# Odd attention steps in two parts: maxima written into PSUM by ScalarE, score products on row halves, denominators from two halves

### What does this kernel compute?

```python
x = x + _L0_attn_ref(_layernorm(x), ...)          # chunked memory layer, 16 heads of 8
x = x + _L0_ffn_ref(_layernorm(x), ...)           # 8 experts, top 2
x = x + _L1_attn_ref(_layernorm(x), Wq, bq, Wk, bk, Wv, bv, Wo, bo)
x = x + _L1_ffn_ref(_layernorm(x), ...)           # 128 -> 512 -> 128, relu

def _L1_attn_ref(x, Wq, bq, Wk, bk, Wv, bv, Wo, bo):      # x: 1 x 2048 x 128
    q = (x @ Wq + bq).reshape(B, S, 16, 64)
    k = x @ Wk + bk                                       # one head of keys, 64
    v = x @ Wv + bv                                       # and of values, 64
    scores = einsum('bshd,btd->bhst', q, k) / sqrt(64)
    w = softmax(scores, axis=-1)
    out = einsum('bhst,btd->bshd', w, v).reshape(B, S, 1024)
    return out @ Wo + bo
```

### What does the change do?

The odd steps (j = 1, 3, 5, 7) no longer have their maxima in a row of the matmul. The maxima leave m16 by a transfer to DRAM and come back twice: as row 64 of qlm for the even steps, and as minus_max, the same row on all 128 partitions. ScalarE writes it, times 64, into banks 2 and 3 ahead of each odd step, and the matmuls add onto it: two over 128 rows, then two over 64 rows, of which the second uses copies of the keys and the low query on partitions 64 to 127. The transposes are gone; the queries of max_pair are taken with stride 4, so that m16's order fits the plain row. The fold is gone; denominators takes both halves of acc, eight matmuls in place of four. max_pair and the reductions run two pairs further ahead, add_denominators and denominators come later in the head, and VectorE's list is reordered. The scratch tensor work moves into a scope that later tensors share.

```diff
@@ SyncE @@
+            def double_low(turn, c):
+                sp.wait_ge(ql_ready, turn * HEADS + c + 1)
+                sp.dma_start(qlow[DK:2 * DK, c % RING, :], qlm[0:DK, c % RING, :]).then_inc(low_doubled[c % 2], 16)
...
             def head(turn, c):
                 if c % 2 == 0 and follow(turn, c) > 1:
                     double_query(turn, c + 2)
                     double_query(turn, c + 3)
+                    double_low(turn, c + 2)
+                    double_low(turn, c + 3)
+                if follow(turn, c):
+                    place_max(turn, c + 1)
...
+            def place_max(turn, c):
+                sp.wait_ge(rowmax_ready, turn * HEADS + c + 1)
+                sp.dma_start(maxima.rearrange("o (p t) -> (o p) t", t=TPB), m16[:, :]).then_inc(max_out, 16)
+                sp.wait_ge(max_out, turn * (16 * HEADS) + 16 * (c + 1))
+                sp.dma_start(minus_max[:, c % 2, :], maxima[0, :].partition_broadcast(P)).then_inc(minus_in[c % 2], 16)
+                sp.dma_start(qlm[DK:DK + 1, c % RING, :], maxima).then_inc(max_in[c % 2], 16)
...
+            for b in range(NB):
+                cols = slice(BT * b, BT * (b + 1))
+                sp.wait_ge(kh_ready, b + 1)
+                sp.dma_start(khigh[DK:2 * DK, cols], khl[0:DK, cols]).then_inc(khigh_in, 16)
+            place_max(0, 0)
@@ GpSimd @@
-            def fold(turn, c):
-                pool.wait_ge(pool_acc, turn * (HEADS * ADDS) + (c + 1) * ADDS)
-                nc.gpsimd.tensor_tensor(acc[:, c % 2, 0, :], acc[:, c % 2, 0, :], acc[:, c % 2, 1, :],
-                                        ALU.add).then_inc(folded, 1)
@@ ScalarE @@
-            def place_max(turn, c):
-                act.wait_ge(tr_ready, turn * HEADS + c + 1)
-                nc.scalar.activation(qlm[DK:DK + 1, c % RING, :], small16[DK:DK + 1, 0:BT],
-                                     ACT.Copy).then_inc(t2_ready, 1)
...
+            def place_max(turn, c, j):
+                if j == 1:
+                    act.wait_ge(minus_in[c % 2], turn * (8 * HEADS) + 16 * (c // 2 + 1))
+                if j > 1 or c > 0:
+                    act.wait_ge(p_ready, turn * (HEADS * STEPS) + c * STEPS + j - 1)
+                nc.scalar.activation(ps[:, 2:4, :], minus_max[:, c % 2, :].unsqueeze(1).broadcast_to([P, 2, BT]),
+                                     ACT.Copy, scale=MSPLIT).then_inc(placed, 1)
...
+                place_max(turn, c, 3)
                 if c % 2 == 0 and after > 1:
                     save_query(turn, c + 2)
                     save_query(turn, c + 3)
@@ -626,14 +657,16 @@
                     save_output(turn, c - 1)
                 exp_step(turn, c, 2)
                 exp_step(turn, c, 3)
+                place_max(turn, c, 5)
                 exp_step(turn, c, 4)
                 exp_step(turn, c, 5)
+                place_max(turn, c, 7)
                 if c >= GROUP and c % GROUP == 6:
                     save_outT(group)
                 exp_step(turn, c, 6)
                 exp_step(turn, c, 7)
                 if after:
-                    place_max(turn, c + 1)
+                    place_max(turn, c + 1, 1)
@@ VectorE @@
                 parity = (c // GROUP - 1) % 2
                 if after == 0:
-                    dve.wait_ge(wo_added, ALL // GROUP - 2)
+                    dve.wait_ge(wo_added, ALL // GROUP - 2 + FREE["wo_added"])
                     for b in range(NB - 1):
                         row_stats(4, b)
                 if after:
-                    pair_max(turn, c + 1, 2)
+                    pair_max(turn, c + 1, 4)
+                    pair_max(turn, c + 1, 5)
+                if c > 0:
+                    add_output(turn, c - 1)
+                if after:
+                    pair_max(turn, c + 1, 6)
                 if c % 2 == 0 and after > 1:
                     low_query(turn, c + 2)
                     low_query(turn, c + 3)
                 if after:
-                    pair_max(turn, c + 1, 3)
-                if c > 0:
-                    add_output(turn, c - 1)
-                if after:
-                    pair_max(turn, c + 1, 4)
-                    pair_max(turn, c + 1, 5)
-                if c > 0:
-                    add_denominators(turn, c - 1)
-                if after:
-                    pair_max(turn, c + 1, 6)
+                    pair_max(turn, c + 1, 7)
+                    row_max(turn, c + 1)
+                if after > 1:
+                    pair_max(turn, c + 2, 0)
                 if c >= GROUP and 2 <= i < 2 + PAIRS:
                     normalise_pair(earlier_group, parity, i - 2)
                 if c >= GROUP and i == GROUP - 1:
                     add_group(earlier_group, parity, turn + (c // GROUP - 1) // 2)
-                if after:
-                    pair_max(turn, c + 1, 7)
-                    row_max(turn, c + 1)
+                if after > 1:
+                    pair_max(turn, c + 2, 1)
+                if after > 1:
+                    pair_max(turn, c + 2, 2)
+                if c > 0:
+                    add_denominators(turn, c - 1)
+                if after > 1:
+                    pair_max(turn, c + 2, 3)
                 if c >= GROUP and i == 0:
                     invert(earlier_group)
-                if after > 1:
-                    pair_max(turn, c + 2, 0)
-                    pair_max(turn, c + 2, 1)
                 if after == 0:
                     for b in range(NB - 1):
                         normalise(4, b)
@@ -998,6 +1034,8 @@
             low_keys(2)
             pair_max(0, 1, 1)
             low_keys(3)
+            pair_max(0, 1, 2)
+            pair_max(0, 1, 3)
             dve.wait_ge(bo_added, 1)
             attention(dve, head)
@@ TensorE @@
                     last = mm(ps[:, OB, t * DK:(t + 1) * DK], tile(8 * n + t), wv[:, :], start=True, stop=True)
                 last.then_inc(vp_psum, 1)
+            def key_tiles(j):
+                return [slice((2 * j + a) * P, (2 * j + a + 1) * P) for a in range(2)]
             def scores(turn, c, j):
-                keys = [slice((2 * j + a) * P, (2 * j + a + 1) * P) for a in range(2)]
                 slot = c % RING
-                if c == 0 and j % 2 == 0:
+                if c == 0:
                     pe.wait_ge(kl_ready, j // 2 + 1)
                     pe.wait_ge(klm_ones, j // 2 + 2)
+                if j >= 2 or c > 0:
+                    pe.wait_ge(p_ready, turn * (HEADS * STEPS) + c * STEPS + j - 1)
+                for a, keys in enumerate(key_tiles(j)):
+                    mm(bank(a), khl[:, keys], qhh[:, slot, :], start=True, stop=False)
+                    if j == 0 and a == 0:
+                        pe.wait_ge(ql_ready, turn * HEADS + c + 1)
+                        pe.wait_ge(max_in[c % 2], turn * (8 * HEADS) + 16 * (c // 2 + 1))
+                    last = mm(bank(a), kh1[:, keys], qlm[:, slot, :], start=False, stop=True)
+                last.then_inc(st_ready, 1)
+            def scores_high(turn, c, j):
                 if c == 0 and j == 1:
                     pe.wait_ge(kl_ready, NB)
-                if j >= 2 or c > 0:
-                    pe.wait_ge(p_ready, turn * (HEADS * STEPS) + c * STEPS + j - 1)
-                for a in range(2):
-                    dst = bank(2 * (j % 2) + a)
-                    mm(dst, khl[:, keys[a]], qhh[:, slot, :], start=True, stop=False)
-                    if j == 0 and a == 0:
-                        pe.wait_ge(ql_ready, turn * HEADS + c + 1)
-                        pe.wait_ge(t2_ready, turn * HEADS + c + 1)
-                    last = mm(dst, kh1[:, keys[a]], qlm[:, slot, :], start=False, stop=True)
-                last.then_inc(st_ready, 1)
+                pe.wait_ge(placed, turn * (HEADS * QUADS) + c * QUADS + j // 2 + 1)
+                for a, keys in enumerate(key_tiles(j)):
+                    mm(bank(2 + a), khl[:, keys], qhh[:, c % RING, :], start=False, stop=False, skip_group_check=True)
+            def scores_low(turn, c, j):
+                slot = c % RING
+                if j == 1:
+                    pe.wait_ge(low_doubled[c % 2], turn * (8 * HEADS) + 16 * (c // 2 + 1))
+                if c == 0:
+                    pe.wait_ge(khigh_in, 16 * NB)
+                keys = key_tiles(j)
+                mm(bank(2), kh1[0:DK, keys[0]], qlm[0:DK, slot, :], start=False, stop=True, skip_group_check=True)
+                mm(bank(3), khigh[DK:2 * DK, keys[1]], qlow[DK:2 * DK, slot, :], start=False, stop=True,
+                   skip_group_check=True).then_inc(st_ready, 1)
             def max_pair(turn, c, i, at=None):
@@ -1238,20 +1298,12 @@
                 if at is None:
                     at = MX
                     pe.wait_ge(mx_free, turn * (HEADS * MPAIRS) + c * MPAIRS + i)
-                rows = slice((i // 2) * P, (i // 2 + 1) * P)
                 for a in range(2):
                     half = slice(DK * a, DK * (a + 1))
                     m = 2 * (i % 2) + a
```

(130 more changed lines are left out.)

### What did one profiled run look like?

How to read it: one execution, slowest core, us unless ns; L and a number is a source line. 1 busy time by engine, 2 the same in 40 slices (tenths; PEclk the granted TensorE clock), 3 DMA queues, 4 the chain that set the end, 5 groups by cost and what they waited for, 6 DMA issues and landing times.

```text
span 1770.1 us, 28602 instructions
## 1 busy us (share of the span) xinstructions
PE 1663.2 (94%) x10104; PEld 740.8 (42%) x10104; DVE 1115.0 (63%) x1612; ACT 729.6 (41%) x951; POOL 1338.9 (76%) x698
## 2 busy tenths in 40 slices
PE   4899988998899999999999999999999999999987
PEld 2798875665233333333333333333333333333335
DVE  6993555556566667566655666666567566666661
ACT  4000113334355545454445445444455454454432
POOL 5885223111599999899988998998899899899990
PEclk8999997999699999999999999999999999999999
DMA  2111100000000010010001000100100010010001
GB/s 77 36 24 28 39 21 27 19 27 3 4 4 4 7 28 4 4 28 4 4 5 29 7 4 4 28 4 4 30 4 6 4 28 4 4 28 4 4 1 48
DMA packets 37501, 28.22 MB, mean 16 GB/s; under 512 B 17392, under 2 KB 31984, under 8 KB 37360
## 3 DMA queue, kind: packets, MB, share of 16 engines
q1 hardware_dynamic: 36928, 26.17, 5.9%
q10 hardware_dynamic: 432, 0.21, 0.1%
HBM read 17.85 MB, written 4.33 MB: 13 GB/s over the span
## 4 chain that ended last, share of the span: by engine, by line
PE 74%; DVE 15%; issue 7%; POOL 2%; ACT 1%; DMA 0%; DVEq 0%; SPq 0%; POOLq 0%; ACTq 0%
PE ps L1265 21%; PE ps L1227 11%; PE ps L1231 10%; PE ps L1245 8%; DVE cmax L894 5%; PE ps L1165 3%; PE ps L1119 2%; PE ps L1063 2%; DVE qlm L907 2%; DVE osum L935 2%; PE ps L1281 2%; PE ps L1295 2%; PE ps L1172 1%; PE ps L1273 1%; PE ps L1174 1%
## 5 line engine op out<-in xcount | busy, mean ns | idle before, releaser
L481 POOL TENSOR_TENSOR acc<-acc,pr 128x1024 f32<-128x1024 f32 x384 | 911.4, 2373 | 105.9 <-ACT pr L603 77.5
L894 DVE TENSOR_REDUCE cmax<-ps 128x1 f32<-128x1024 f32 x512 | 626.0, 1223 | 450.8 <-PE ps L1245 448.8
L603 ACT ACTIVATE pr<-ps 128x1024 f32<-128x1024 f32 x512 | 496.8, 1021 | 569.2 <-PE ps L1231 569.2
L1265 PE MATMUL ps<-pr,vt 128*64 128x512 f32 x2048 | 497.0, 605 | 12.5 <-DVE osum L915 12.5
L1227 PE MATMUL ps<-qhh,khl 128*128 128x512 f16 x1024 | 394.2, 385 | 5.7 <-issue 5.2
L1231 PE MATMUL ps<-qlm,kh 65*128 65x512 f16 x1024 | 392.4, 383 | 0.0
L1265 PEld LDWEIGHTS ps<-pr,vt 128*64 128x64 f32 x2048 | 129.7, 136 | 213.0 <-issue 176.4
L1245 PE MATMUL ps<-khh,qhh 64*128 64x512 f16 x1024 | 201.5, 390 | 18.0 <-DVE cmax L894 17.3
L1245 PEld LDWEIGHTS ps<-khh,qhh 64*128 64x128 f16 x1024 | 49.6, 93 | 309.8 <-DVE cmax L894 174.9
L1227 PEld LDWEIGHTS ps<-qhh,khl 128*128 128x128 f16 x1024 | 100.4, 98 | 159.7 <-issue 66.8
L481 POOL TENSOR_TENSOR acc<-pr 128x1024 f32<-128x1024 f32 x64 | 150.2, 2346 | 8.0 <-ACT pr L603 8.0
(11 more groups left out here) (166 smaller groups left out, 1720.3 us busy)
## 6 DMA issues: line engine op xcount, KB each, us to landing
share<-inverses SPq DMA_DIRECT2D x16, 512.0 KB, 6.4
qhh<-qhh SPq DMA_DIRECT2D x64, 64.0 KB, 1.9
scratch<-ukk SPq DMA_DIRECT2D x32, 96.0 KB, 1.9
sub<-scratch SPq DMA_DIRECT2D x64, 48.0 KB, 1.9
ew<-in_ew SPq DMA_DIRECT2D x24, 128.0 KB, 2.2
x<-in_x SPq DMA_DIRECT2D x4, 256.0 KB, 5.4
out<-x SPq DMA_DIRECT2D x4, 256.0 KB, 2.3
wq<-in_wq SPq DMA_DIRECT2D x1, 512.0 KB, 5.0
```

Source lines behind the costliest of these rows:

```text
L481: nc.gpsimd.tensor_tensor(acc[:, c % 2, :, :], first, pr[:, j, :, :], ALU.add).then_inc(pool_acc, 1)
L603: nc.scalar.activation(pr[:, j, :, :], ps[:, 2 * (j % 2):2 * (j % 2) + 2, :], ACT.Exp).then_inc(p_ready, 1)
L894: V.tensor_reduce(cmax[:, c % 2, i // 2, i % 2:i % 2 + 1], ps[:, at:at + 2, :].rearrange("p b c -> p (b c)"), AX.X, ALU.max).then_inc(mx_f ...
L1265: last = mm(ps[DK * a:DK * (a + 1), OB, :], vt[:, t, :], pr[:, t // 2, a, :], start=(t < 2), stop=(t >= KT - 2))
```

### How fast was the old version?

| | before |
|---|---|
| median of 3 runs | 1770.85 us (1768.38 to 1772.97) |
| the profiled execution, own time and span | 1772.03 us, 1770.1 us |
| PE busy in the span | 1663.2 us (94%) |
| POOL busy | 1338.9 us (76%) |
| DVE busy | 1115.0 us (63%) |
| ACT busy | 729.6 us (41%) |
| ACT exponential of a step (L603), 512 times | 1021 ns each |
| POOL sum of probabilities (L481, 384 and 64 times) | 2373 and 2346 ns each |
| POOL fold (L486), 64 times | 1273 ns each |
| 800 to 1400 us: PE, POOL, DVE, ACT busy | 583.01, 538.92, 382.72, 291.22 us |
| copy of a query by the DMA queue, issue to landing | 1.9 us |

### What was predicted before the run?

TensorE's own list was taken to bound the attention; 41 + 20 - 16 - 4 + 1 - 4 = 38 us saved gave 1733 us, range 1712 to 1768, with chances of faster 0.84, the same 0.07, slower 0.09.

### What happened to the run time?

New time over old: 0.993, so faster.

The kernel takes 1758.72 us after the change (median of 4 runs, 1757.23 to 1759.65) against 1771.32 us before (4 runs): a ratio of 0.993, interval 0.9913 to 0.9947. It is faster by 12.6 us, where 38 us were forecast. The profiled execution has a span of 1757.0 us.

A forecast was written before the change was run, and what follows sets the result against it.

The forecast's parts named there:

- What bounds the attention: Sixteen-head attention, over two thirds of the span: TensorE sets the time, busy 583 of 600 us, so its own list plus new waits counts.
- VectorE's new order: Heads that normalise: VectorE's reordered list still makes TensorE wait a little, 4 us added.
- The odd step: Odd steps with the maxima's pair: 1.29 us falls to 1.17 or 1.07; 0.16 x 256 steps = 41 us saved.
- Transposes 0.31 us less, denominators 0.25 us more a head: TensorE's list per head: four transposes gone, 20 us saved over 64 heads; four more denominator matmuls, plus 16 us.
- Queries with stride 4: Maxima's weights read four values apart: if 512 pairs each took 0.1 us longer, 51 us added, 1784 us; slower 0.09.
- The maxima's transfers: Off TensorE's path: the transfers that bring the maxima have some 5 us, so no cost was counted.
- ScalarE's write ends 1 us early: Ahead of odd steps: ScalarE's write of some 1.0 us ends about 1 us before TensorE asks for it.
- Start 4 us more, end 1 us less: Kernel's two ends: the start gains two chained transfers of about 2 us each, plus 4; the end loses a fold, minus 1.

### Why was the prediction wrong?

The main cause of the measured outcome: the two matmuls on row halves in the odd steps save TensorE 0.22 us each, 56 us over the 256 odd steps, but they bring 28.8 us. In the 28 of 64 heads in which VectorE normalises outputs, almost nothing of it arrives. With the odd steps alone put back the kernel took 1787.5 us, 28.8 more than after and 16.5 more than before; of that the 28 heads gave 4.3 us, the 30 ordinary others 19.3. What takes the gain away is a multiply on VectorE that waits for an instruction of GpSimd. It stands between two reductions of maxima that TensorE waits for, and these now come in a shorter time. With the multiply left out the kernel took 1738.4 us, 20.3 less than after.

Point by point:

- **What bounds the attention: TensorE's list, with 4 us set aside for VectorE in the heads that normalise.** This is the step that failed. The list was right for the 30 ordinary heads: forecast 0.70 us less each (0.64 for four odd steps, 0.31 for the transposes, less 0.25 for the denominators), measured 0.68. For the 28 heads that normalise it gave 19.6 us, less the 4 set aside; 0.1 us came. There VectorE sets the time. The multiply's price was not taken from its rows, where it took 1.9 us and made such a head 0.4 us longer than one without it. After the change it makes it 0.9 to 1.2 us longer.
- **"VectorE's new order", blamed in that term for the 4 us.** The order is the smaller part. With the old odd steps back the 28 heads took 4.2 us more than before the change, where the forecast's other terms make it 2.3 us. Of the 15.5 us missing in these heads the other 13.6 are the odd steps': 17.9 us were counted for them there, 4.3 came. The shorter steps shorten the two intervals between maxima's matmuls in which VectorE must do reduction, multiply and reduction, from 4.4 to 4.2 us, in both even and odd heads. At the same time the multiply became longer, from 1.96 us on the mean before to 2.20 with the new order and the old steps and 2.42 with both. Cut to one column it still took 1.7 to 2.0 us beside GpSimd, 0.16 with GpSimd idle, and the kernel took 1749.3 us. Moved behind the next reduction it left the kernel at 1756.0 us.
- **The odd step, 0.12 to 0.22 us saved each, 0.16 taken.** The mechanism was right and the upper bound is what was measured on TensorE: 1.07 us against 1.29. The ordinary heads still gained 0.70 us from it and not 0.88, since TensorE now waits some 0.2 us a head for VectorE's addition to the outputs or for ScalarE's exponential. That their total, 0.68 us, came so near to the forecast 0.70 is in part luck: steps saved more, and a wait that was not counted took it. The Trainium skill, page TensorEngine Tiling (Array Packing), "Theoretical Speedup", has up to twofold for a small dimension of 64 or less. The trace agrees between two pairs (0.23 us for two matmuls, against 0.22 for one of 128 rows); the step into the first pair costs 0.31.
- **Transposes 0.31 us less, denominators 0.25 us more a head.** The transposes are gone, the denominators went from 0.36 to 0.58 us, 0.22 more.
- **Queries with stride 4, named as the way to a slower kernel at 0.1 us a pair.** A pair from the weighing to the next score matmul went from 0.32 to 0.34 us, and one of its weight loads from 93 to 109 ns on the mean. At most 0.02 x 512 = 10 us; the stride was not tried by itself.
- **The maxima's transfers "have some 5 us", ScalarE's write ends 1 us early.** Right for most heads of the kernel after, but with no room. In head 28, from the issue of the first transfer to the start of the write it took 1015.44 - 1008.69 = 6.75 us, and the write ended 1.2 us ahead of TensorE's need (at 1016.47, used at 1017.63). As soon as heads get shorter it is late: with multiply and transfer both out the kernel took 1723.6 us, 14.8 less than with the multiply alone out, and all ordinary heads took the 17.46 and 18.77 us of the kernel after's heads without a multiply. This second limit took little here, 1.8 us of listed waits, but it takes part of any gain elsewhere.
- **Start 4 us more, end 1 us less.** The two transfers took 2.9 and 4.0 us, not 2 each. Even so the start came out 2.8 us shorter by head 1 (the first score matmul 3.7 us later, the first head 6.5 us shorter; why the first head is so much shorter was not tested). The tail came out 7.0 us longer. In it 3.6 us are TensorE's wait for an addition that VectorE does behind the statistics, which begin later now that denominators come at the end of a head. Taking that wait away left the tail at 75.3 us and the kernel at 1765.9. The granted clock stood at half for 17.0 us of the tail in both, 6.8 us more than before; what the longer tail is worth stays unsettled.
- **The turns of the loop, not named.** The two heads around each turn took 3.2 us more in all, where 2.8 less were counted. The half clock lasted 3.4 us longer at each of them, and TensorE sat idle 3.5 us more in all ahead of the first odd step. What causes this idle time stays open.

The sum: 38 us were forecast and 13 came. Spread over the parts, 0.70 us for each of the 64 heads and then the 4 and 1 us of the start, the end and VectorE, the forecast was 3.3 us more to the start of head 1, 15.6 less in the 28 heads, 2.8 less at the turns, 21.0 less in the ordinary heads and 1.7 less from the last head on. Missing are 15.5 us in the heads that normalise, 8.7 in the tail, 6.0 at the turns of the loop and 0.6 in the ordinary heads; against that stand 6.1 us more at the start.

### What carries over to other kernels?

A saving in the busiest engine's list is counted per kind of head or iteration, not by the mean. List the iterations that hold an extra instruction on another engine, and check there how long two intervals between handshakes will be after the change, against that engine's work in them. For a VectorE instruction with two operands in SBUF, take the duration from the rows beside GpSimd's work. Making it 512 times smaller brought 9.5 us here, moving it 2.8, leaving it out 20.3; moving GpSimd's sums was not tried. And a transfer chain that is just in time is the next limit for whatever gets faster.

### What was not expected of the hardware?

A multiply of one column on VectorE, both operands in SBUF, took 1.7 to 2.0 us beside GpSimd's additions of 2.4 us, and ended in all 28 cases within 0.02 us of the end of one of them; with 512 columns it ended 0.55 us behind one. With GpSimd idle the two took 0.16 and 0.69 us. The reductions from PSUM took 1.22 us in every kernel, whatever GpSimd did. The Trainium skill, page SBUF — State Buffer, "SBUF: two separate sides", says that a VectorE operation with two inputs in SBUF and a GpSimd operation that reads SBUF share a pair of ports as an exclusive lock, held for the whole instruction. GpSimd's sums read acc and pr in SBUF, and the trace agrees for VectorE's side: its multiply ended behind GpSimd's sum each time.

Two transfers one behind the other, of 1 KB to DRAM and back to 128 partitions, took 2.9 to 3.1 and 4.0 to 4.3 us in the median from issue to landing, against 1.9 us for a 64 KB copy within SBUF. In two kernels whose attention loop was the same the median of the second was 4.0 and 4.3 us.
